# Attention over heads with stationary weights: three rounded matmul passes, no rotation of q and k, two token halves on the two partition halves

**Profile.** How to read it: one execution, slowest core, us unless ns; L and a number is a source line. 1 busy time by engine, 2 the same in 40 slices (tenths; PEclk the granted TensorE clock), 3 DMA queues, 4 the chain that set the end, 5 groups by cost and what they waited for, 6 DMA issues and landing times. The chain is left out here.

```text
span 3788.7 us, 58581 instructions
## 1 busy us (share of the span) xinstructions
PE 3476.4 (92%) x18620; PEld 2879.8 (76%) x18620; DVE 2218.1 (59%) x3524; ACT 1634.6 (43%) x2828; POOL 715.8 (19%) x832
## 2 busy tenths in 40 slices
PE   7899697999788999997869999999999999999987
PEld 6788666788756555554458888888889999999886
DVE  4366432446532444541267766777777777777777
ACT  3233222323221123222146665556555666666665
POOL 0144100034300112111113331111111111221211
PEclk9998598999778999988979999999999999999999
DMA  3433032343124200004347777777778788888887
GB/s 98 146 106 106 14 120 100 108 136 119 42 90 163 89 17 22 11 11 157 116 153 222 227 219 222 236 236 238 242 244 252 248 262 259 259 268 277 273 300 252
DMA packets 225809, 631.00 MB, mean 167 GB/s; under 512 B 25328, under 2 KB 76944, under 8 KB 225712
## 3 DMA queue, kind: packets, MB, share of 16 engines
q1 hardware_dynamic: 188192, 510.58, 39.6%
q0 software_dynamic: 35408, 115.00, 12.4%
q10 hardware_dynamic: 2112, 4.19, 0.3%
HBM read 558.33 MB, written 71.45 MB: 166 GB/s over the span
## 5 line engine op out<-in xcount | busy, mean ns | idle before, releaser
L1769 PE MATMUL bank<-e_xT,e_gu_hi 128*128 128x512 f32 (+8 forms) x3696 | 767.4, 349 | 15.3 <-DVE e_xT L1655 7.6
L1769 PEld LDWEIGHTS bank<-e_xT,e_gu_hi 128*128 128x128 f32 x3696 | 612.9, 189 | 64.0 <-issue 13.0
L1648 DVE TENSOR_TENSOR e_gu_lo<-raw,e_gu_hi 128x1024 fp32r<-128x1024 f32 x468 | 563.3, 1224 | 115.8 <-ACT e_gu_hi L1706 111.1
L1706 ACT ACTIVATE e_gu_hi<-raw 128x1024 fp32r<-128x1024 f32 x468 | 485.2, 1052 | 118.0 <-DMA raw<-in_e_w 81.2
L1771 PEld LDWEIGHTS bank<-e_xT,e_gu_lo 128*128 128x128 f32 x3696 | 480.5, 191 | 14.5
L1771 PE MATMUL bank<-e_xT,e_gu_lo 128*128 128x256 f32 (+8 forms) x3696 | 485.7, 274 | 0.0
L1648 DVE TENSOR_TENSOR e_dn_lo<-raw,e_dn_hi 128x1024 fp32r<-128x1024 f32 x252 | 308.8, 1225 | 91.8 <-ACT e_dn_hi L1706 85.9
L1784 PE MATMUL bank<-e_dn_hi,e_hT 128*128 128x512 f32 x780 | 317.1, 407 | 6.7 <-POOL e_wcol L1613 6.7
L1786 PE MATMUL bank<-e_dn_hi,e_hT 128*128 128x512 f32 x780 | 308.9, 396 | 0.0
L1785 PE MATMUL bank<-e_dn_lo,e_hT 128*128 128x512 f32 x780 | 308.7, 396 | 0.0
L1706 ACT ACTIVATE e_dn_hi<-raw 128x1024 fp32r<-128x1024 f32 x252 | 265.1, 1052 | 29.1 <-DMA raw<-in_e_w 29.0
(11 more groups left out here) (317 smaller groups left out, 6057.9 us busy)
## 6 DMA issues: line engine op xcount, KB each, us to landing
raw<-in_e_w SPq DMA_DIRECT2D x720, 512.0 KB, 5.0
c_cT<-in_ctxT SPq DMA_DIRECT2D x32, 1024.0 KB, 5.8
q_hw<-in_head_w SPq DMA_DIRECT2D x32, 512.0 KB, 3.6
m_raw<-in_wo SPq DMA_DIRECT2D x64, 256.0 KB, 2.6
tmp_kvr<-c_row SPq DMA_DIRECT2D x32, 384.0 KB, 4.2
q_x<-in_x SPq DMA_DIRECT2D x8, 512.0 KB, 3.7
m_wv<-in_head_v SPq DMA_DIRECT2D x32, 128.0 KB, 2.0
m_x<-in_x SPq DMA_DIRECT2D x2, 2048.0 KB, 8.3
```

Of the source, the lines that this page charges most:

```text
L1648: v.tensor_tensor(w_at(j)[1][:], raw_at(j)[:], w_at(j)[0][:], ALU.subtract).then_inc(s.w_lo, 1)
L1706: act.activation(w_at(j)[0][:], raw_at(j)[:], ACT.Copy).then_inc(s.w_hi, 1)
L1769: pe.matmul(out[:, :, 0:n], w[0][:, k, :], xT[:, k, :, 0:n], start=(k == 0), stop=False)
```

**Old kernel.**

| what | us |
|---|---|
| median of 3 runs | 3793.38 (3793.32 to 3803.92) |
| the profiled execution, its own time | 3790.36 |
| its span in the profile | 3788.7 |
| TensorE matmul busy | 3476.4 (92%) |
| VectorE busy | 2218.1 (59%) |
| ScalarE busy | 1634.6 (43%) |
| GpSimd busy | 715.8 (19%) |

**Reference program.**

```python
def _L0_attn_ref(x, Wq, bq, Wk, bk, Wv, bv, Wo, bo):
    B, S, E = x.shape            # 16, 64, 1024
    H, D = (N_HEADS, HEAD_DIM)   # 16, 64
    q = (x @ Wq.T + bq).reshape(B, S, H, D)
    k = (x @ Wk.T + bk).reshape(B, S, H, D)
    v = (x @ Wv.T + bv).reshape(B, S, H, D)
    cos, sin = _rope_tables(S, D)    # by token: the same for all heads of a token
    q = _apply_rope(q, cos, sin)
    k = _apply_rope(k, cos, sin)
    qk = jnp.einsum('bshd,bstd->bsht', q, k) / jnp.sqrt(jnp.float32(D))
    att = jax.nn.softmax(qk, axis=-1)
    out = jnp.einsum('bsht,bstd->bshd', att, v)
    out = jnp.swapaxes(out, 1, 2).reshape(B, S, E)
    return out @ Wo.T + bo
x = x + _L0_attn_ref(_layernorm(x, axis=-1), ...)
```

**Patch.** The weights become the stationary operand, in 24 pieces of 1024x128 (1024 inputs, 128 outputs, that is two heads), and 512 tokens (one half) move. Each fp32 operand is split into a rounded part and a rounded rest (`_hi`, `_lo`, type float32r), and three products of the four are summed: hi·hi, lo·hi, hi·lo. GpSimd makes the rounded part of a weight piece, VectorE the rest. The result has the head's elements on the partitions, so that q, k and v are not transposed by head any more; the even head of a piece is taken by ScalarE, the odd one by VectorE, both with the bias, into the lower 64 partitions for the first half of the tokens and the upper 64 for the second. The weights are streamed twice, once for each half. The rotation and its tables go. The maximum is given to the exponential as its bias, the sums come from the exponential's accumulation, and the division is applied to the output. The order: pieces of the first half; x of the second half transposed; then for each batch of the first half three pieces of the second beside its attention; then the attention of the second half's eight batches alone. The code of the new `heads` follows (lines taken out are those of the function above).

```diff
--- before.py
+++ after.py
...
+        s = semaphores(nc, ctx, "h", "raw_in0 raw_in1 raw_in2 c_in x_in x_free xn_ready xn_free ln sq spare x_turned xT_hi xT_lo"
+                       " w_hi w_lo proj_done taken_act taken_dve score_done masked mx shift exps inverse turned pT_taken v_turned"
+                       " v_taken out_done o_ready o_st")
+        pair = lambda n, s: [sb(n + "_hi", s, F32R), sb(n + "_lo", s, F32R)]
+        raw_in = (s.raw_in0, s.raw_in1, s.raw_in2)
+        raw = [sb(f"raw{i}", [P, KC * P]) for i in range(HRING)]
+        w = [pair(f"w{i}", [P, KC * P]) for i in range(HRING)]
+        bias = sb("bias", [P, 3 * KC])
...
+        xn = [sb(f"xn{i}", [P, D]) for i in range(HTILES)]
+        xT = pair("xT", [P, KC, HT])
...
+        hT = [sb(f"T{n}", [P, HALF_B * GRP, NH, LQ // GRP]) for n in "qkv"]
...
+        PIECE = 3 * KC
+        PROJ, XT, SC, PT, VG, OG = (0, 1), ((2, 3), (4, 5)), (2, 3), (4, 5), 6, 7
...
+        def phases(first, pieces, turns, steps, alone):
+
+            first()
+            for j in range(PIECE):
+                pieces(j)
+            turns()
+            for i in range(HALF_B):
+                steps(i, PIECE + 3 * i)
+            alone()
...
+                def load_w(j):
+                    if j >= HRING:
+                        sp.wait_ge(s.w_lo, j - HRING + 1)
+                    sp.dma_start(raw[j % HRING][:], d.heads_w[j % PIECE]).then_inc(raw_in[j % HRING], 16)
...
+                for t in range(1, HTILES):
                     load_x(t)
+                    load_w(t) if t < HRING else None
+                for j in range(HRING, PIECE):
+                    load_w(j)
+                    if j % 4 == 0 and j // 4 <= HTILES:
+                        load_x(HTILES - 1 + j // 4)
+                for i in range(HALF_B):
+                    for j in range(3):
+                        load_w(PIECE + 3 * i + j)
+                    if i > 0:
...
+                for j in range(2 * PIECE):
+                    g.wait_ge(raw_in[j % HRING], (j // HRING + 1) * 16)
+                    if j >= HRING:
+                        g.wait_ge(s.proj_done, j - HRING + 1)
+                    g.tensor_copy(w[j % HRING][0][:], raw[j % HRING][:]).then_inc(s.w_hi, 1)
...
+                def split_x(t):
+                    for m in range(2):
+                        v.wait_ge(s.xT_hi, 2 * t + m + 1)
+                        at_t = slice(t % HTILES * P, (t % HTILES + 1) * P)
+                        v.tensor_tensor(xT[1][:, 4 * m:4 * m + 4, at_t], ps[XT[t % 2][m]][:].rearrange("p (k m) -> p k m", m=P),
+                                        xT[0][:, 4 * m:4 * m + 4, at_t], ALU.subtract).then_inc(s.xT_lo, 1)
+
+                def split_weights(j):
+                    v.wait_ge(s.w_hi, j + 1)
+                    v.tensor_tensor(w[j % HRING][1][:], raw[j % HRING][:], w[j % HRING][0][:], ALU.subtract).then_inc(s.w_lo, 1)
+
+                def take_odd(j):
+                    half, n, c = j // PIECE, j % PIECE // KC, j % KC
+                    if j == 0:
+                        v.wait_ge(s.c_in, 32)
+                    v.wait_ge(s.proj_done, j + 1)
+                    v.tensor_scalar(hT[n][rows_of(half), :, 2 * c + 1, :], ps[PROJ[j % 2]][DH:P, :].rearrange("p (g t) -> p g t", g=HALF_B * GRP),
+                                    bias[DH:P, j % PIECE:j % PIECE + 1], None, ALU.add).then_inc(s.taken_dve, 1)
...
+                def mask(i):
+                    for m in range(2):
+                        part, top = sc[:, 4 * m:4 * m + 4, :], mx[:, i % 2, 4 * m:4 * m + 4]
+                        v.wait_ge(s.score_done, 2 * i + m + 1)
+                        if i > 0:
+                            v.wait_ge(s.exps, 2 * (i - 1) + m + 1)
+                        v.tensor_tensor(part.rearrange("p g m -> p (g m)"), ps[SC[m]][:], bmask[:], ALU.add).then_inc(s.masked, 1)
+                        v.wait_ge(s.masked, 2 * i + m + 1)
+                        v.tensor_reduce(top, part, AX.X, ALU.max).then_inc(s.mx, 1)
+                        v.wait_ge(s.mx, 2 * i + m + 1)
+                        v.tensor_scalar(top, top, -DH ** -0.5, None, ALU.mult).then_inc(s.shift, 1)
...
+                def ahead(j):
+                    if j + 2 < 2 * PIECE:
+                        split_weights(j + 2)
+
+                def first():
+                    norm(0)
+                    split_weights(0)
+                    for t in range(HTILES):
+                        if t + 1 < HTILES:
+                            norm(t + 1)
+                        split_x(t)
+                    split_weights(1)
+
+                def piece(j):
+                    ahead(j)
+                    if j % 4 == 2 and j // 4 < HTILES:
+                        norm(HTILES + j // 4)
+                    take_odd(j)
+
+                def turns():
+                    for t in range(HTILES, 2 * HTILES):
+                        split_x(t)
+                    mask(0)
+
+                def step(i, j):
+                    ahead(j)
+                    take_odd(j)
+                    invert(i)
+                    if i + 1 < HALF_B:
+                        mask(i + 1)
+                    ahead(j + 1)
+                    take_odd(j + 1)
+                    ahead(j + 2)
+                    take_odd(j + 2)
+                    take_out(i)
+
+                def alone():
+                    mask(HALF_B)
+                    for i in range(HALF_B, B):
+                        if i + 1 < B:
+                            mask(i + 1)
+                        invert(i)
+                        take_out(i)
+
+                phases(first, piece, turns, step, alone)
...
+                def take_even(j):
+                    half, n, c = j // PIECE, j % PIECE // KC, j % KC
+                    if j == 0:
+                        act.wait_ge(s.c_in, 32)
+                    act.wait_ge(s.proj_done, j + 1)
+                    act.activation(hT[n][rows_of(half), :, 2 * c, :], ps[PROJ[j % 2]][0:DH, :].rearrange("p (g t) -> p g t", g=HALF_B * GRP),
+                                   ACT.Identity, bias=bias[0:DH, j % PIECE:j % PIECE + 1]).then_inc(s.taken_act, 1)
+
+                def exps(i):
+                    for m in range(2):
+                        act.wait_ge(s.shift, 2 * i + m + 1)
+                        if i > 0:
+                            act.wait_ge(s.turned, 2 * (i - 1) + m + 1)
+                        for g in range(4 * m, 4 * m + 4):
+                            e = act.activation(pr[:, g, :], sc[:, g, :], ACT.Exp, bias=mx[:, i % 2, g:g + 1], scale=DH ** -0.5,
+                                               accum_out=rs[:, i % 2, g:g + 1])
+                        e.then_inc(s.exps, 1)
...
+                def step(i, j):
+                    exps(i)
+                    take_even(j)
+                    take_v(i)
+                    take_even(j + 1)
+                    take_pT(i)
+                    take_even(j + 2)
+
+                def alone():
+                    exps(HALF_B)
+                    for i in range(HALF_B, B):
+                        take_v(i)
+                        take_pT(i)
+                        if i + 1 < B:
+                            exps(i + 1)
+
+                phases(first, piece, turns, step, alone)
...
+                def turn_x(t):
+                    pe.wait_ge(s.xn_ready, t + 1)
+                    if t % HTILES > 1:
+                        pe.wait_ge(s.xT_lo, 2 * t - 2)
                     for k in range(KC):
...
+                        mm = pe.transpose(ps[XT[t % 2][k // 4]][:, (k % 4) * P:(k % 4 + 1) * P], xn[t % HTILES][:, k * P:(k + 1) * P], ident)
+                        if k == 3:
+                            mm.then_inc(s.x_turned, 1)
+                    mm.then_inc(s.x_turned, 1)
+                    pe.sem_inc(s.xn_free, 1)
+
+                def project(j):
+                    half = j // PIECE
+                    parts = [z[:].rearrange("p (k f) -> p k f", f=P) for z in w[j % HRING]]
+                    pe.wait_ge(s.w_lo, j + 1)
+                    pe.wait_ge(s.xT_lo, 2 * HTILES * (half + 1))
+                    if j > 1:
+                        pe.wait_ge(s.taken_act, j - 1)
+                        pe.wait_ge(s.taken_dve, j - 1)
+                    for a, z in ((0, 0), (1, 0), (0, 1)):
+                        for k in range(KC):
+                            mm = pe.matmul(ps[PROJ[j % 2]][:], parts[a][:, k, :], xT[z][:, k, :],
+                                           start=(a == 0 and z == 0 and k == 0), stop=(z == 1 and k == KC - 1))
...
+                def group(n, i, g):
+                    return hT[n][rows_of(i // HALF_B), i % HALF_B * GRP + g].rearrange("p h t -> p (h t)")
+
+                def scores(i):
+                    half = i // HALF_B
+                    if i % HALF_B == 0:
+                        pe.wait_ge(s.taken_act, PIECE * (half + 1))
+                        pe.wait_ge(s.taken_dve, PIECE * (half + 1))
```

(236 more changed lines are left out.)

88 lines of the change are left out of this document (1 added, 87 removed).

**Estimate beforehand.** TensorE was taken to bound the attention stage over heads: 332 + 43 - 261 = 114 us removed, 41 given back, 22 of old waste gone, net 95 us faster. Expected 3696 us, between 3668 and 3720.

**After the run.** Faster: a run takes 1.6% less time than it did.

The changed kernel takes 3734.76 us (median; 3732.12 to 3737.41), against 3793.35 us for the kernel before in the same comparison: a ratio of 0.9835, with a 95% interval of 0.9816 to 0.9854. The forecast was 3696 us, between 3668 and 3720. The profiled execution has a span of 3732.3 us. All of the difference lies in `heads`: from the first transposes of x to the end of the last weighted sum it took 1213.85 to 1717.36 us, 503.5 us, and takes 1215.84 to 1660.87 us, 445.0 us, which is 58.5 us less.

What follows compares the result with a forecast made beforehand.

Steps and rivals of the forecast that it cites:

- TensorE sets the pace: Attention stage over heads: TensorE's rows follow nearly without a gap, so the change is worth what leaves its stream, less waits.
- the strongest way to a slower end: Weight split on GpSimd and VectorE: at 10 us per piece, 48 pieces would pace the stage, about 3830 us; slower 0.04.
- What the change removes, 114 us: TensorE's work in the heads stage: 332 us projections and 43 us turns go, 261 us rounded matmuls come, 114 us less.
- The price of a rounded matmul: Projection pieces: 0.227 us each as in the merge stage, 261 us for 1152 of them.
- The tail: Last eight batches, no projection to hide behind: 1 us of waits each and some lower clock, 14 us in all given back.
- The start: Before the first piece: four x tiles pass one x buffer, about 7 us for each further one, 20 us given back.
- The turn between the halves: Between the two halves of the tokens: the transposes stand alone, 7 us given back.
- the old stage's own waste: Old heads stage: some 14 us idle in the 31 us tail and some 8 us early wait for weights go, 22 us gained.

**Why the prediction was right about the direction and wrong about the size.**

The change made the kernel 58.6 us faster, 3734.8 us against 3793.4, because TensorE bounds this stage and does less in it: 48 pieces of 24 rounded matmuls at 0.233 us are 269 us, in place of 48 projection groups of 6.92 us, 332 us, and 24 head-wise turns of q, k and v, 42 us, are gone. That is 105 us taken out. About 47 us came back, most of it in two stretches in which the new order leaves attention or the loads of x alone: the tail of eight batches at half of TensorE's clock, and a start that loads x through one buffer. The forecast was 95 us faster, and its range ended 15 us below the measured time.

- **TensorE sets the pace: right.** With a fourth product per piece, 384 matmuls more, the stage grew by 90.0 us, the full price of the matmuls. The splitting of the weights on GpSimd and VectorE, which the forecast named as the strongest way to a slower end, takes 1.04 and 1.22 us a piece and is hidden in 5.60 us of matmuls.

- **What the change removes, 114 us: nearly right,** 105 us measured. The price of a rounded matmul was taken from the merge stage, 0.227 us, and is 0.233 us here, 8 us over 1152 of them. Ordering the products by chunk, as the merge stage has them, left it at 0.233 us.

- **The tail, the step that failed.** The last eight batches have no projections beside them. The forecast gave them their own work at the full clock plus 14 us for waits and "some lower clock". Their work is some 5.4 us a batch at the full clock: with eight 512-column matmuls put into each batch, which nobody reads, a batch took 7.24 us, and 1.87 us of it are those matmuls. So the forecast had some 57 us in all; the tail took 85.5 us, 28.5 more. The granted clock was 0.52 over the whole tail, that is the lower of the two levels, 1.2 GHz, for nearly all of it, though TensorE was busy 92% of the time; just before, with projections between the same attention steps, it was 1.00.

  The Trainium skill, "TensorE: Matmul & The Clock Gate", section "The HAM clock gate (the "warmup" mystery)", names the same two levels, which the trace bears out. Its section "HAM oscillation — how this bites in real kernels" puts a fall of the clock down to long idle gaps of the engine. The trace does not bear that out for this tail: its batches had one wait of 0.73 us each, and with sixteen small transposes put in that place they ran without any at the same 0.52, and the stage was 8.8 us longer. With the eight 512-column matmuls per batch instead the clock was back at 2.4 GHz before the first batch was over, 0.95 over the tail, and the stage was 23.6 us shorter; the kernel took 3710.7 us, inside the forecast's range. So what ran, not how busy the engine was, made the difference.

  The old kernel had shown the lower clock in such a stretch too, there with idle time in it. Its weighted sums took 5.78 us in its last tile, which stands alone, and 3.79 us in three of the seven tiles of the loop (4.85 to 5.83 us in the other four). The first row is such a fast one; the second is the stretch of the old last tile (length, busy us and instructions of PE, PEld, DVE, ACT and POOL, granted clock, DMA share, GB/s), with a clock of 0.72:

```profile
1381.03 3.79 PE L1125 MATMUL bank<-h_vg,h_pT 128*128 128x64 f32 x32 [0.69 <-ACT h_vg L1003]
...
1686.40:1717.40 31.00, 22.48 (x146) 19.74 (x145) 13.86 (x24) 13.19 (x25) 0.73 (x1) 0.72 0.05 17
```

- **The start, mis-sized.** The forecast gave 7 us for each further tile of x through the one buffer, 20 us in all. A round takes 11.1 us. The load is issued only when the normalisation before is done, and VectorE can use it only 7.7 us after its issue (1215.87 to 1223.57 us), waiting 6.5 us of that, where a load of that size landed after 3.7 us in the stage of the queries. A weight piece of the same size is issued right behind each load of x; what part that has in the 7.7 us no run shows. The stretch from the first transposes to the first projection is 36.6 us, where the old kernel had 3.2 us; without its own transposes, some 3.5 us, it is 13 us more than forecast. With every tile loaded straight into a buffer of its own the stretch was 19.8 us and the stage 16.8 us shorter. The clock is also at its lower level there: the first eight projection matmuls took 3.55 us instead of 1.87.

- **The turn between the halves: right in its length,** 7 us forecast and 6.7 us measured, but some 3.5 us of it are transposes that the forecast also had in the unchanged work.

- **The sum.** Too little was given for the tail (28.5 us), the start (13), the price of a matmul (8), the lower clock in the first projections after the start and after the turn (4), and the attention steps, which are slightly slower than in the old loop (3): some 57 us, where the forecast was off by 36.5. The rest went the other way: 4 us of the turn, counted twice, and some 16 us of the old stage's own waste. For that waste the forecast credited 22 us, 14 us of idling in the old last tile and 8 us of early waits for weights. Both were read too high: TensorE idled 8.5 of the 31 us of the old last tile (the row shown above), and waited 4.4 us for weights. But by the rows of the old trace some 38 us of waste went, with 0.69 us of waiting ahead of the weighted sums of each tile and some 20 us of lower clock, three times some 3.4 us of it in the loop, as at 1319 us. That errors of both signs partly cancel is luck, and so in part is it that the kernel with the start and the tail mended together took 3698 us, where the forecast had 3696.

What stays open is why the rounded matmul takes 0.233 us here and 0.227 us in the merge stage, and which property of the small matmuls keeps the clock low: only two kinds of filler were tried, and they differ in columns, in rows and in type at once.

**What to carry to other kernels.**

When an overlap is rearranged, price each stretch that is left without its partner by the clock that such a stretch already shows in the trace, not by the durations of the steady loop: here the same matmuls cost twice as much alone. A batch of work that is now needed before the first matmul wants as many buffers as it has tiles, or the latency of each load is paid in turn. Passes that are taken out of the engine that bounds a stage are worth their full start-to-start price, as long as the work that prepares them stays hidden.

**What the runs showed of the hardware.**

TensorE can be busy 99% of a stretch and be granted 0.52 of its clock throughout (attention matmuls of 64 and 128 columns, with transposes); eight 512-column rounded matmuls a batch brought it back to the upper level and made a tail with more work 23 us shorter. A plain fp32 matmul of 512 columns takes 0.865 us and a rounded one 0.233 us, a factor of 3.7. The Trainium skill, "FP8 and Floating Point Precision", section "TensorE Precision Notes", says that true fp32 goes through the array in four passes; the factor agrees with it roughly. VectorE's two-operand subtraction on 128x1024 took 1.22 us. It starts when GpSimd's copy of the piece has ended (copy from 1300.32 us for 1.04, subtraction from 1301.39), and in this stage no copy ran during a subtraction. In the old stage VectorE's rotation of q ran at the same time as GpSimd's rotation of k, and a step of the same size took 3.26 us (VectorE from 1425.02 us, GpSimd from 1424.51 for 2.68 us and on). What part of the difference the overlap has, no run here separates.
